# TensorE multiplies a zeroed tile while it waits at the head of each local attention and each gated MLP

## The chip, the cores and the metric

The kernel runs on all 8 cores of one Trainium2 chip, as one program. Each core takes 4 of the 32 sequences of 256 tokens by 128 channels and never talks to another core. The metric is the device time in microseconds of the slowest core; three runs of the kernel before have a median of 604.15 us (601.92 to 605.0).

## The reference, cut to what matters

Four layers follow each other, each between a layernorm ahead and a layernorm behind, with a residual: a token attention, a local-attention transformer of depth 2, a latent attention, and a mixture of experts. The change sits in the second of them:

```python
for l in range(2):                                   # DEPTH
    h = shift_token(x)                               # upper half of the channels, one token later
    q, k, v = split(h @ wqkv[l])                     # 8 heads of 64
    q, k = rotary_xpos(l2norm(q) * qs, l2norm(k) * ksc)
    x = x + local_attention(q, k, v) @ wo[l]         # window 64, looks one window back
    h = layernorm(shift_token(x)) * lg + lb
    a, g = split(h @ w1[l] + b1[l])                  # 341 each
    x = x + (a * gelu(g)) @ w2[l] + b2[l]
```

## The kernel before, in words

The activations of a core stay in SBUF for the whole kernel. The layers run one after the other, each as a block in which every engine has its own instruction list, with all waits written out as semaphore counts; a block begins on an engine once all engines have left the block ahead. `window_attention` (line 1062) is called for layer 0 and 1, `gated_mlp` (line 1630) right behind each.

Within a layer `pipeline` makes steps: in each step an engine works on up to four sequences at once, called `ahead`, `front`, `back` and `done`, each one stage further. The local attention has 4 sequences and so 7 steps; the gated MLP takes sequences in pairs and has 2 pairs and 5 steps. `Seq.first` and `Seq.second` mark sequence 0 and 1.

What TensorE does in a local attention, in its order: in step 0 only the transposes `zT` of sequence 0 (line 1506, out `w_short`). ScalarE copies them shifted into `hT` (lines 1443 and 1444), rounds them to `hT_high` (line 165), and GpSimd makes the rest `hT_low` (line 168; for sequence 1 it is VectorE). In step 1 come the projections of sequence 0, each product as three matmuls by halves (`halves_product`, lines 173 to 175): K (6 matmuls into `w_c`), V (3, and later 3, into `w_short`) and Q (6 into `w_c`, once ScalarE has taken the raw K out), and then `zT` of sequence 1, which waits for VectorE's `w_z_copy` (line 364 in layer 0, 369 in layer 1). In step 2 it projects K of sequence 1, transposes K of sequence 0 (`w_a`), then Q (`w_b`), and makes the scores.

Behind the K projection of sequence 0 ScalarE squares it (line 1384) and copies it raw (line 1375); VectorE reduces the squares (1255), clips (1260), multiplies the cosines (1268) and copies or scales `z_copy` of sequence 1; GpSimd multiplies the sines (1162) and takes a power for the inverse lengths (1175).

In a gated MLP TensorE starts with the transposes `xnT` of pair 0 (line 1841, out `m_x`) and the shift of pair 1 (lines 1820 and 1822, out `m_o`). Behind the transposes ScalarE makes `m_hT` and its high half, VectorE the low half, and then TensorE does 18 matmuls of 512 columns into the two rings `gate_in` and `linear_in` and later the products with `w2` (line 1807).

Constants are set by VectorE in a first block of its own, `set_constants` (line 2568); SyncE issues the first load of `x` in the block behind it.

Of the kernel before, what the change touches and what calls it, by code (L numbers as in the profile page):

```python
# [19 lines left out]
P = 128  # L20
# [125 lines left out]
def wait_apart(nc, eng, c, sem, value, at=0):  # L146


    eng.wait_ge(sem, value)
    nc.vector.tensor_copy(c["carrier"][:, at:at + 1], c["eps"][:, 0:1])  # L150


class Halves:
# [908 lines left out]
def window_attention(nc, n_seq, x, z, w, c, layer, shift, entry, following, leaving_stage, behind):  # L1062
# [15 lines left out]
    with ExitStack() as ctx:  # L1078
# [64 lines left out]
        with nc.Block() as block:  # L1143
# [311 lines left out]
            def _(pe):  # L1455
# [25 lines left out]

                def projected(kind, front):
                    of[kind].wait_free(pe, kind, front)
                    if kind == "K":
                        pe.wait_ge(h_low.sem, h_low.done("h", front))
                    at = "QKV".index(kind) * INNER
                    for t in range(TILES):
                        ins = halves_product(
                            nc, of[kind].bank(kind, front)[:, t * BANK:(t + 1) * BANK],
                            hT_halves.at(slice(None), slice(t * P, (t + 1) * P)),  # L1490
                            w["wqkv_halves"].at(slice(None), layer, slice(at, at + INNER)))
                    ins.then_inc(of[kind].filled.sem, 1)
# [59 lines left out]
                def step(ahead, front, back, done):  # L1552
# [29 lines left out]
                    if back:  # L1582
                        masked(1, back)
                        scores(1, back)
                    if ahead:
                        pe.wait_ge(copied.sem, copied.done("z", ahead))
                        transposed("zT", ahead, [z_copy[:, t] for t in range(TILES)])
# [42 lines left out]
def gated_mlp(nc, n_seq, x, z, w, c, layer, shift, entry, following, next_weights):  # L1630
# [6 lines left out]
    with ExitStack() as ctx:  # L1637
# [27 lines left out]
        with nc.Block() as block:  # L1665
# [133 lines left out]
            def _(pe):  # L1799
# [25 lines left out]

                def step(ahead, front, back, done):
                    if back:
                        pe.wait_ge(h_low.sem, h_low.done("h", back))
                        for n, rows in enumerate(CHUNKS):
                            for name, ring_, at in (("g", gate_in, HID), ("a", linear_in, 0)):  # L1830
# [720 lines left out]
def chip_constants(nc, ctx):  # L2551

    def sb(name, shape, dt=F32):
# [7 lines left out]
        "mask_window": sb("mask_window", [P, SPAN], BF16),  # L2561
        "minus_half": sb("minus_half", [P, 16]),
        "eps": sb("eps", [P, 2 * TILES]),
        "carrier": sb("carrier", [P, 4]),
    }


def set_constants(nc, c):
    with ExitStack() as staging:
        ready = staging.enter_context(nc.semaphore("constants_ready"))  # L2570
        with nc.Block() as block:
            @block.vector
            def _(dve):
                nc.vector.memset(c["minus_half"][:, :], -0.5).then_inc(ready, 1)
                nc.vector.memset(c["eps"][:, :], LN_EPS).then_inc(ready, 1)
                nc.vector.memset(c["shifter"][:, :], 0.0).then_inc(ready, 1)
                dve.wait_ge(ready, 3)

# [250 lines left out]
```

## Time and profile before

| | |
|---|---|
| median of 3 runs | 604.15 us (601.92 to 605.0) |
| the profiled execution, its own time | 604.44 us |
| its span, slowest core (7) | 602.5 us |
| spans of the 8 cores | 593.5 to 602.5 us |
| mean granted TensorE clock of core 7 | 0.925 of full speed |
| TensorE busy | 490.3 us, 81% |
| VectorE, ScalarE, GpSimd busy | 390.9, 361.0, 294.3 us |

The profile is of one execution, and its times count from the first instruction of each core. The time of the execution has 1.9 us more than the span of the slowest core. The granted clock of TensorE is given in shares of 2.4 GHz: 1.00 is 2.4 GHz and 0.50 is 1.2 GHz; a value between them is a stretch that had both. The first local attention begins at about 143 us, the first gated MLP at 245, the second local attention at 265, the second gated MLP at 363, and the latent attention at 384 us, in core 7.

### The profile page before, as it was taken

The page shows a single profiled execution, that of the slowest core. Times are in us where ns is not written, and L with a number is a line of the kernel's source. Part 1 is how long each engine was busy: PE and PEld are TensorE (multiplying, and loading weights), DVE is VectorE, ACT ScalarE, POOL GpSimd, SP SyncE. Part 2 cuts the span into 40 slices and gives each one's busy share as a digit, 9 for nine tenths or more (in the row PEclk, how much of TensorE's full clock was granted, in tenths as well). Part 3 has the DMA queues.
Part 4 walks back from the last instruction along what each step waited for, and adds up shares of the span by engine and source line. Part 5 has one row for each costly group of instructions (what it writes and reads, how often), then busy time and mean ns, then how long its engine had stood idle before and what let it go on. Part 6 is the DMA issues. An engine that isn't in the chain of part 4 may idle for free. (4 is left out here: it accounts for less than half of the span.)

```text
span 602.5 us, 12058 instructions; the slowest of 8 cores (593.5 to 602.5 us)
## 1 busy us (share of the span) xinstructions
PE 490.3 (81%) x4557; PEld 404.7 (67%) x4557; DVE 390.9 (65%) x953; ACT 361.0 (60%) x853; POOL 294.3 (49%) x312
## 2 busy tenths in 40 slices
PE   1688887975679987776799878787989998769995
PEld 1456666654457887654578766666778887669995
DVE  2075767974978765448797655557678677734764
ACT  2367989782577865535778654376857667423441
POOL 2263978764967840158768401442546344511110
PEclk9777989997788988988899999898989999998999
DMA  7400000003200010000000100400000000000000
GB/s 189 127 2 2 3 1 1 3 1 111 70 26 23 8 35 2 1 1 18 19 8 12 35 3 1 130 11 2 2 1 2 2 1 2 1 1 2 10 10 18
DMA packets 14188, 13.50 MB, mean 22 GB/s; under 512 B 4018, under 2 KB 11954, under 8 KB 14002
## 3 DMA queue, kind: packets, MB, share of 16 engines
q1 hardware_dynamic: 14130, 12.72, 7.7%
q8 instruction: 37, 0.61, 0.4%
q14 instruction: 21, 0.17, 0.1%
HBM read 9.02 MB, written 0.52 MB: 16 GB/s over the span
## 5 line engine op out<-in xcount | busy, mean ns | idle before, releaser
L2089 ACT ACTIVATE l_probs<-l_act,l_neg_max 128x256 f32<-128x256 f32 (+1 forms) x128 | 52.0, 425 | 40.3 <-DVE l_neg_max L2023 40.2
L684 POOL TENSOR_TENSOR t_probs<-t_probs,t_neg_max 128x512 f32<-128x512 f32 x48 | 48.8, 1039 | 35.3 <-DVE t_neg_max L759 35.3
L1991 POOL TENSOR_TENSOR l_probs<-l_probs,l_sums 128x512 f32<-128x512 f32 x48 | 49.1, 1041 | 30.3 <-DVE l_sums L2041 30.3
L749 DVE SCALAR_TENSOR_TENSOR t_probs<-t_tanh_qk,token_pack_sb,t_dve 128x512 f32<-128x512 f32 x48 | 33.6, 741 | 42.4 <-ACT t_tanh_qk L865 42.4
L922 PE MATMUL t_act<-t_qk,t_q_kept 32*128 32x256 f32 (+1 forms) x256 | 31.6, 381 | 9.0 <-DVE t_probs L749 8.8
L2444 ACT ACTIVATE e_hT<-e_act 128x512 f32<-128x512 f32 x32 | 19.0, 596 | 30.1 <-PE e_act L175 30.1
L2492 PE MATMUL e_dve<-e_sb,e_hT 128*128 128x128 f32 x248 | 33.9, 281 | 3.2 <-ACT e_hT L2444 3.2
L865 ACT ACTIVATE t_tanh_qk<-t_act,t_inv_beta 128x512 f32<-128x512 f32 x48 | 30.8, 705 | 7.1 <-PE t_act L922 7.1
L1175 POOL TENSOR_TENSOR w_invQ<-w_lengthsQ,minus_half 128x16 f32<-128x16 f32 x8 | 30.2, 3781 | 9.4 <-DVE w_lengthsQ L1260 9.2
L2492 PEld LDWEIGHTS e_dve<-e_sb,e_hT 128*128 128x128 f32 x248 | 31.4, 197 | 3.4 <-ACT e_hT L2444 3.4
L2165 PE MATMUL l_dve<-ident_sb,l_probs 128*128 128x128 f32 x192 | 28.7, 295 | 5.5 <-DVE l_pT L2032 5.2
L922 PEld LDWEIGHTS t_act<-t_qk,t_q_kept 32*128 32x128 f32 x256 | 22.5, 216 | 15.5 <-ACT t_tanh_qk L865 5.7
L2154 PE MATMUL l_act<-l_kT,l_qT 64*128 64x128 f32 (+1 forms) x256 | 27.7, 344 | 6.2 <-ACT l_probs L2089 6.2
L2032 DVE COPY l_pT<-l_dve 128x512 f32<-128x512 f32 x48 | 30.8, 678 | 1.5 <-PE l_dve L2165 1.4
L929 PE MATMUL t_dve<-t_bits,t_left_kept 32*128 32x256 f32 (+1 forms) x256 | 31.6, 383 | 0.0
L2017 DVE TENSOR_TENSOR l_act<-l_act,mask_rows 128x256 f32<-128x256 f32 (+1 forms) x48 | 22.2, 509 | 13.2 <-PE l_act L2154 13.1
L1411 ACT ACTIVATE w_probs<-w_a,w_bias,w_invQ 128x128 f32<-128x128 f32 x64 | 23.3, 469 | 12.3 <-DVE w_bias L1289 12.3
L2023 DVE TENSOR_REDUCE l_neg_max<-l_act 128x2 f32<-128x512 f32 (+1 forms) x48 | 30.6, 679 | 0.0
L2165 PEld LDWEIGHTS l_dve<-ident_sb,l_probs 128*128 128x128 f32 x192 | 22.2, 148 | 12.4 <-DVE l_pT L2032 6.8
L759 DVE TENSOR_REDUCE t_neg_max<-t_probs 128x2 f32<-128x512 f32 (+1 forms) x48 | 30.5, 676 | 0.0
L882 ACT ACTIVATE t_probs<-t_probs 128x512 f32<-128x512 f32 x48 | 28.5, 650 | 2.7 <-POOL t_probs L684 2.7
L1162 POOL TENSOR_TENSOR w_swappedK<-w_rawK,w_table 128x512 f32<-128x512 f32 x16 | 27.2, 1718 | 5.1 <-ACT w_rawK L1375 5.1
(318 smaller groups left out, 1585.6 us busy)
## 6 DMA issues: line engine op xcount, KB each, us to landing
w_v_mid<-w_v SPq DMA_DIRECT2D x16, 130.0 KB, 2.3
wqkv_sb<-L_ffn_wqkv SPq DMA_DIRECT2D x2, 768.0 KB, 8.1
kv_up_sb<-L_attn_w_kv_up SPq DMA_DIRECT2D x1, 1024.0 KB, 5.0
e_sb<-L_ffn_w SPq DMA_DIRECT2D x1, 1024.0 KB, 5.3
e_sb<-L_ffn_w SPq DMA_DIRECT2D x8, 128.0 KB, 5.0
w_sb<-L_ffn_w SPq DMA_DIRECT2D x2, 341.0 KB, 8.0
token_pack_sb<-token_pack SPq DMA_DIRECT2D x1, 560.5 KB, 6.0
x_sb<-x SPq DMA_DIRECT2D x2, 256.0 KB, 5.5
```

The source lines that it names most:

```text
L684: nc.gpsimd.tensor_tensor(p, p, neg_max[:, j, 0:len(gs)].unsqueeze(2) .broadcast_to((P, len(gs), P * (t + 1))), ALU.add).then_inc(shifted. ...
L749: nc.vector.scalar_tensor_tensor(probs[:, j % SLOTS, :], tanh_qk[:, j % TANHS, :], alpha, to_dve.bank("bil" + name, back)[:, :], ALU.mult, ...
L759: nc.vector.tensor_reduce(neg_max[:, j, 0:len(gs)], probs[:, j % SLOTS, :].rearrange("p (h j) -> p h j", h=len(gs)), AX.X, ALU.max, negate ...
L865: nc.scalar.activation(tanh_qk[:, j % TANHS, :], to_act.bank("raw" + name, back)[:, :], ACT.Tanh, scale=inv_beta[:, :])\
L922: ins = nc.tensor.matmul(to_act.bank("raw" + name, back)[:, at], q_kept[u][rows, g, tile], qk[u][rows, 1, 0:width], start=s == 0, stop=last)
L929: nc.tensor.matmul(to_dve.bank("bil" + name, back)[:, at], left_kept[u][rows, g, tile], bits[u][rows, 0:width], start=s == 0, stop=False)
L1991: nc.gpsimd.tensor_tensor(p, p, sums[:, at, 0:len(hs)].unsqueeze(2) .broadcast_to((P, len(hs), P * (t + 1))), ALU.mult).then_inc(divided.s ...
L2023: nc.vector.tensor_reduce(neg_max[:, units.index(name), 0:len(hs)], to_act.bank("s" + name, back)[:, :].rearrange("p (h j) -> p h j", h=le ...
L2032: nc.vector.tensor_copy(pT[:, units.index(name), :], to_dve.bank(job, seq)[:, :])\
L2089: ins = nc.scalar.activation(probs[:, at % SLOTS, s * width:(s + 1) * width], bank[:, s * width:(s + 1) * width], ACT.Exp, bias=neg_max[:, ...
L2165: ins = nc.tensor.transpose(to_dve.bank(job, back)[:, b * P:(b + 1) * P], probs[:, slot, b * P:(b + 1) * P], c["ident"][:, :])
L2492: ins = nc.tensor.matmul(to_dve.bank(job, seq)[:, (e % half) * D:(e % half + 1) * D], hT[:, e % 2, f, t * P:(t + 1) * P], w["e2"][:, e, f, :],
```

## The change

TensorE gets further matmuls at three places, all of one kind: a bf16 tile `blank` of zeros (128 by 512) is multiplied by its own first 128 columns, into a PSUM bank that the next real product will overwrite, with `start` set, so that the values computed stay the same. The places are: ahead of the wait for `hT_low` of the first K projection of a local attention (6 matmuls); ahead of the wait for `z_copy` before `zT` of sequence 0 (2) and of sequence 1 (6); and ahead of the wait for `hT_low` of the first pair in a gated MLP (6). That is 20 for each of the two layers. VectorE fills `blank` once, ahead of the three other constants.

```diff
+def keep_busy(nc, c, out, times):
+
+    for _ in range(times):
+        nc.tensor.matmul(out, c["blank"][:, 0:P], c["blank"][:, :], start=True, stop=True)
...
                 def projected(kind, front):
                     of[kind].wait_free(pe, kind, front)
+                    if kind == "K" and front.first:
+                        keep_busy(nc, c, of[kind].bank(kind, front)[:, 0:BANK], 6)
                     if kind == "K":
                         pe.wait_ge(h_low.sem, h_low.done("h", front))
...
+                    if ahead and (ahead.first or ahead.second):
+                        short.wait_free(pe, "zT", ahead)
+                        keep_busy(nc, c, short.bank("zT", ahead)[:, :], 2 if ahead.first else 6)
                     if ahead:
                         pe.wait_ge(copied.sem, copied.done("z", ahead))
                         transposed("zT", ahead, [z_copy[:, t] for t in range(TILES)])
...
                     if back:
+                        if back.first:
+                            gate_in.wait_free(pe, "g0", back)
+                            keep_busy(nc, c, gate_in.bank("g0", back)[:, :], 6)
                         pe.wait_ge(h_low.sem, h_low.done("h", back))
...
+        "blank": sb("blank", [P, BANK], BF16),
...
             def _(dve):
+                nc.vector.memset(c["blank"][:, :], 0.0).then_inc(ready, 1)
                 nc.vector.memset(c["minus_half"][:, :], -0.5).then_inc(ready, 1)
...
-                dve.wait_ge(ready, 3)
+                dve.wait_ge(ready, 4)
```

## Rows read from the trace of the kernel before

**Rows 1.** All cores: span and mean granted clock.

```profile
core 0: 596.0 us, clock 0.941
...
core 6: 593.6 us, clock 0.946
core 7: 602.5 us, clock 0.925
```

**Rows 2.** Core 7, stretches: PE, PEld, DVE, ACT, POOL busy, clock, DMA share, GB/s.

```profile
143.20:146.70 3.50, 0.66 (x2) 0.29 (x2) 3.10 (x17) 1.14 (x3) 1.41 (x8) 0.50 0.28 66
146.70:149.90 3.20, 3.12 (x7) 2.51 (x8) 0.18 (x1) 0.15 (x1) 2.89 (x6) 0.50 0.94 366
150.00:153.00 3.00, 2.53 (x11) 1.74 (x10) 2.90 (x7) 2.66 (x4) 1.98 (x3) 1.00 0.93 285
268.10:272.70 4.60, 4.52 (x11) 3.56 (x12) 0.40 (x1) 1.56 (x2) 0.02 (x1) 0.50 0.00 0
279.80:282.50 2.70, 2.70 (x6) 2.04 (x7) 2.66 (x3) 0.00 (x0) 2.67 (x2) 0.50 0.00 0
245.00:248.40 3.40, 1.46 (x11) 1.30 (x11) 0.88 (x3) 2.24 (x3) 0.87 (x2) 1.00 0.01 2
```

**Rows 3.** Core 7, head of the first local attention: start, us, engine, line, operation.

```profile
143.98 0.66 PE L1506 MATMUL w_short<-ident_sb,w_z_copy 128*128 128x128 f32 x2 [1.01 <-PEq L638]
...
146.01 0.72 POOL L168 TENSOR_TENSOR w_hT_low<-w_hT,w_hT_high 128x256 fp32r<-128x256 f32 x1 [1.50 <-ACT w_hT_high L165]
...
146.78 0.80 PE L173 MATMUL w_c<-wqkv_high,w_hT_high 128*128 128x512 f32 x1 [2.15 <-POOL w_hT_low L168]
...
149.08 0.63 PE L175 MATMUL w_c<-wqkv_low,w_hT_high 128*128 128x512 f32 x1
...
149.75 1.02 ACT L1384 ACTIVATE w_squaresK<-w_c 128x1024 f32<-128x1024 f32 x1 [3.82 <-PE w_c L175]
...
150.81 1.22 DVE L1255 TENSOR_REDUCE w_lengthsK<-w_squaresK 128x16 f32<-128x1024 f32 x1
```

**Rows 4.** Core 7, the Q projection right behind, and `zT` of sequence 1.

```profile
151.73 0.50 PE L173 MATMUL w_c<-wqkv_high,w_hT_high 128*128 128x512 f32 x1 [0.47 <-ACT w_rawK L1375]
...
153.01 0.40 PE L175 MATMUL w_c<-wqkv_low,w_hT_high 128*128 128x512 f32 x1
155.87 0.44 PE L1506 MATMUL w_short<-ident_sb,w_z_copy 128*128 128x128 f32 x2 [2.46 <-DVE w_z_copy L364]
```

**Rows 5.** Core 7, head of the second local attention, and its `zT` of sequence 1.

```profile
265.58 0.41 PE L1506 MATMUL w_short<-ident_sb,w_z_copy 128*128 128x128 f32 x2 [2.27 <-PEq L1665]
266.14 0.37 ACT L1443 COPY w_hT<-w_short 64x256 f32<-64x256 f32 x1 [3.94 <-POOL h L1151]
268.18 0.79 PE L173 MATMUL w_c<-wqkv_high,w_hT_high 128*128 128x512 f32 x1 [2.19 <-POOL w_hT_low L168]
...
270.47 0.63 PE L175 MATMUL w_c<-wqkv_low,w_hT_high 128*128 128x512 f32 x1
...
277.00 0.44 PE L1506 MATMUL w_short<-ident_sb,w_z_copy 128*128 128x128 f32 x2 [2.22 <-DVE w_z_copy L369]
```

**Rows 6.** Core 7, TensorE at the head of the first gated MLP.

```profile
245.45 0.63 PE L1841 MATMUL m_x<-ident_sb,m_xn 128*128 128x128 f32 x4 [0.85 <-PEq L1143]
...
248.40 0.50 PE L173 MATMUL m_g<-m_hT_high,w_high 128*128 128x512 f32 x1 [1.49 <-DVE m_hT_low L168]
```

**Rows 7.** Core 7, the matmuls of bf16 masks, by line: ns min/median/max; then two of them.

```profile
L1463 PE MATMUL w_a<-w_masks,ident_bf x16: 379/379/379, 165.5 to 343.2; 128*128 128x512 bf16 x16
...
165.45 0.59 PE L1463 MATMUL w_a<-w_masks,ident_bf 128*128 128x512 bf16 x2
```

**Rows 8.** Core 7, step 2 of the first local attention on TensorE and VectorE.

```profile
158.67 0.79 PE L173 MATMUL w_c<-wqkv_high,w_hT_high 128*128 128x512 f32 x1 [2.36 <-ACT w_rawQ L1375]
...
158.43 1.23 DVE L1339 TENSOR_TENSOR w_turnedK<-w_turnedK,w_invK 128x1024 f32<-128x1024 f32 x1 [0.40 <-POOL w_invK L1175]
...
163.24 1.23 DVE L1277 TENSOR_TENSOR w_turnedQ<-w_turnedQ,w_swappedQ 128x1024 f32<-128x1024 f32 x1
...
164.52 1.10 PE L1506 MATMUL w_b<-ident_sb,w_turnedQ 128*128 128x128 f32 x8 [0.33 <-DVE w_turnedQ L1277]
```

**Rows 9.** Core 7, the constants and the first load.

```profile
0.92 0.27 DVE L2576 MEMSET shifter<- 128x256 f32 x1
...
1.70 0.44 SPq L2545 DMA_DIRECT2D x_sb<-x  x1
```

**Rows 10.** Core 0: first `zT` and first `xnT`.

```profile
139.74 0.66 PE L1506 MATMUL w_short<-ident_sb,w_z_copy 128*128 128x128 f32 x2 [1.01 <-PEq L638]
...
237.61 0.63 PE L1841 MATMUL m_x<-ident_sb,m_xn 128*128 128x128 f32 x4 [0.85 <-PEq L1143]
```

## The prediction, made before the changed kernel ran

> **What bounds the kernel now.** I read the cores first, then the busy times, then stretches of granted clock, and then the order of the instructions around each of the places of the change. The spans of the cores differ by 9 us, and the slowest has the lowest mean clock [rows 1]. TensorE is the busiest engine of the page (81%), but that is an average. Around the heads of the local attention it is not short of work to do but waits, and two things count there: how long the operands of the next product take to come, and at which clock that product then runs.
>
> The stretches show the second. From the beginning of the first local attention TensorE has only the two transposes to do, and its clock is 0.50, 1.2 GHz; it stays there while the K projection runs without a gap, and only behind that is it 1.00, 2.4 GHz. The second local attention is alike, and so is the K projection of sequence 1 in its step 2. The head of the gated MLP ran at 1.00 [rows 2]. What the low clock costs is read from two products of one shape: the first K projection lasts from 146.78 to 149.71 us, 2.93 us [rows 3]; the Q projection behind it, at the full clock, from 151.73 to 153.41, 1.68 us [rows 4]. So 1.25 us hang on the clock for each six matmuls of 512 columns.
>
> Is the K projection of sequence 0 on the path? Yes: ScalarE waited 3.82 us for it, and VectorE starts on the squares right behind ScalarE [rows 3]; with an empty pipeline nothing else is there to do, and all of step 1 hangs on it.
>
> Is the K projection of sequence 1 on the path? It runs in 1.2 GHz too, from 158.67. But VectorE works from 158.43 to 164.47 without waiting for it, and TensorE's next product that counts, the transposes of Q, waits for VectorE [rows 8]. I hold that one hidden.
>
> **The change part by part.** First the price of a filler. The trace has bf16 matmuls of the same form, 128x512: 379 ns each, and two of them take 0.59 us, so each adds 0.21 us at 2.4 GHz [rows 7]. No row has one at 1.2 GHz. The spacing of the 512-column K matmuls there bounds it: five spacings from 146.78 to 149.08, 0.46 us [rows 3], or half the speed of the row, 0.42. I take 0.43. Two fillers are thus 0.43 or 0.86 us, six are 1.3 or 2.6 us.
>
> *The two fillers ahead of zT of sequence 0.* The operand is there already: TensorE waits for nothing but the beginning of the block (its releaser is its own queue) [rows 3, 5]. So nothing hides them. In the first local attention the clock is low: +0.86 us on zT. In the second it was still high when zT ran: zT comes 0.43 us later, of which ScalarE feels about 0.28, since it was held by GpSimd's clearing of `h` until 266.14 while zT ended at 265.99 [rows 5]. Queued behind them are only those transposes, and for these wait ScalarE's copies, the low half on GpSimd and the K projection.
>
> *The six ahead of K.* They fill the wait between zT and K, 2.15 us and 2.19 us [rows 3, 5]. At 2.4 GHz they fit (1.3). At 1.2 GHz they take 2.6 and stick out by 0.4. For K of the first local attention: if the clock is low all through, it starts 0.86 + about 0.25 = 1.1 us later, with an end up to 1.1 later. If the fillers bring the clock up before K starts, K is ready at 147.63 and takes 1.68: it ends at 149.3, 0.4 earlier. The rows show the rise only after TensorE had worked densely for a stretch [rows 2], and the change makes that dense stretch begin at 143.98 instead of 146.78; whether the rise comes before K I can't read from one execution. Bounds -0.4 and +1.1; I take the middle, +0.3. For the second: operands +0.28, the fillers at low clock until about 268.9, so +0.7 if the clock stays low; with a high clock 268.46 + 1.68 = 270.1 against 271.1, -1.0. The head there begins at the high clock, so the good end is a little nearer: I take -0.2.
>
> A rule bears on this. The Trainium skill ("TensorE: Matmul & The Clock Gate", Part 1, on the HAM clock gate) says that the throttled state is the default and activity releases it. By that rule the fillers would release it before K in both layers, and the two terms would be -0.4 and -1.0. The rows agree as to the direction, since the clock rose behind dense work, and leave the moment open.
>
> *The six ahead of zT of sequence 1.* They stand behind Q, which ends at 153.41; zT starts at 155.87 and waited 2.46 us for VectorE, 2.22 in the second [rows 4, 5]. At the full clock that these stretches have, 1.3 us are hidden. The added wait for the free bank is for V's first tile, copied out long before. They could hold the clock up for K of sequence 1; I cost that at nothing since that product is hidden [rows 8]. If that cover were gone, it would be 1.25 us each. Term 0, bounds 0 and -1.25 for each layer.
>
> *The six of the gated MLP.* TensorE waits 1.49 us for the low half [rows 6]; six fillers at the full clock need 1.3. Hidden, term 0; and nothing to gain, since the clock was 1.00 there [rows 2]. At a low clock, 2.6 - 1.49 = +1.1 for each of the two.
>
> *The constant.* VectorE's fill of `blank` comes in the very first block, and SyncE's load of `x` starts only behind it. 256 f32 elements took 0.27 us [rows 9]; 512 bf16 take from half of that (bytes at twice the pace) to twice it: 0.13 to 0.54. It shifts everything: +0.3.
>
> The sum: +0.3 (constant) +0.3 (first attention) -0.2 (second) + 0 + 0 = +0.4 us, against the profiled execution's own 604.44 us (602.5 span and 1.9 around it): 604.8. That execution lies 0.3 above the median of the three runs, so for a median I say 604.5.
>
> **The rivals.**
>
> *No change of the clock, only the fillers' cost.* The release comes as late as before, relative to K. Then +1.1 and +0.7 and the constant's 0.3: 604.15 + 2.1 = 606.2. For it: in the first attention the clock had fallen before the block began, and the two transposes did not raise it [rows 2]. Against it: the dense stretch begins 2.8 us earlier. 20%. This is also the case in which the change doesn't do what it says.
>
> *Faster: all K projections at 2.4 GHz, and the second one counts.* Four times 1.25 = 5.0 saved, less the unhidden fillers (0.86 + 0.28) and the constant 0.3: 604.15 - 3.6 = 600.6. For it: TensorE's list has K of sequence 1 ahead of the transposes of K of sequence 0. Against it: VectorE doesn't wait there [rows 8]. A relative of it has the same size: core 0 takes 97.87 us from its first zT to its first xnT [rows 10], core 7 101.47 [rows 3, 6]; if the shift of the work against the chip's clock decisions spared the slow cores that, it would be 3.6 less. 15%.
>
> *Slower: fillers at 1.2 GHz where they now seem hidden.* If TensorE enters the gated MLPs at the low clock, its fillers outlast the wait by 1.1 us each; with +1.1 and +0.7 in the attentions, the constant at 0.54, that is +4.5, 608.7. It decides from the point at which the clock at 246.9 is 0.50. Against it: the row has 1.00 [rows 2]. The other way round of the relative above (other cores drawn into the slow tail) is of the same size. 13%.
>
> **How the numbers follow.** My forecast, 604.5, has 52%; its own range is 602.8 to 606. The first rival, 606.2, is still within 0.5% of the median; 0.5% or 3.0 us is about what a measurement of this kernel can tell from no change, as three runs of the kernel before lie 3.1 us apart. So no change has 52 + 20 = 72%, faster 15% and slower 13%. The range leaves out a part of each outer case: 601.6 to 607.0.
>
> **What would show it.** In the changed kernel's trace: fillers of about 0.21 us (or 0.43 at 0.50) each; the first zT 0.43 to 0.86 us behind the beginning of its block; the wait of TensorE for `w_hT_low` gone or a few tenths; the K projection of sequence 0 at 1.7 instead of 2.9 us, where the clock came up; 11 to 12 us between the first and the second zT, as before (155.87 - 143.98 = 11.9 and 277.00 - 265.58 = 11.4), less or more by tenths; no idle time of TensorE that hangs on the fillers in the gated MLP; the first DMA at 1.8 to 2.2 instead of 1.70. I would be wrong if step 2 became shorter with a fast K projection of sequence 1, if the gated MLPs began at 0.50, or if the spans moved by more than 3 us with these rows unchanged, which would be the clock elsewhere.

## The result: 606.53 us, slower by 0.37%

| | kernel before | changed kernel |
|---|---|---|
| median of 20 executions each, on the same chip | 604.66 us | 606.53 us |
| lowest | 601.56 us | 604.66 us |
| mean span of a core | 596.9 to 598.0 us | 600.76 us |
| profiled execution: own time, span of the slowest core | 604.44, 602.5 us | 605.84, 604.1 us |

The ratio of the times is 1.0037 with a 95% interval of 1.0020 to 1.0054. In some executions of every kernel, such as the one of 621.44 us, cores of one die have a lower granted clock and take longer: the ratios, the mean spans and the medians of the experiments leave these out, and the counts of stages leave out the profile of experiment 12, which is of such an execution. The time lies in the predicted range and within 0.5% of the kernel before, but the interval does not reach 1: this is a small loss and not nothing. The third row is the finer measure used below. It averages the spans of all eight cores over the executions, with an error of 0.2 to 0.8 us. The two ends for the kernel before are those of the three sets of runs beside the experiments, so in that row the two kernels did not run side by side.

The cores of the changed kernel's profile (to be held against [rows 1]) and TensorE's busy time on its page:

```profile
core 0: 594.2 us, clock 0.952
...
core 5: 603.6 us, clock 0.942
core 6: 604.1 us, clock 0.942
core 7: 597.4 us, clock 0.944
```

```profile
PE 495.1 (82%) x4571; PEld 405.7 (67%) x4597; DVE 390.6 (65%) x954; ACT 361.3 (60%) x853; POOL 294.5 (49%) x312
```

No core stands out; the cores still differ by 10 us. TensorE is busier by a point, which says nothing of the time. So I cut the span of each core into stages. Marks are the first `zT` of a local attention, the first transposes for `m_x` of the gated MLP behind it, the first `l_act` of the latent attention and the first `e_act` of the last part. The lengths in us, from the starts of those instructions on all eight cores:

| stage | before, mean (range) | changed, mean (range) |
|---|---|---|
| first attention | 99.40 (97.77 to 101.51) | 100.77 (99.01 to 101.42) |
| first MLP, up to the next `zT` | 20.13 (20.11 to 20.14) | 20.65 (20.55 to 20.84) |
| second attention | 97.58 (97.12 to 97.72) | 97.12 (96.90 to 97.22) |
| second MLP | 20.66 | 20.66 |
| latent attention | 151.97 (151.5 to 154.1) | 152.26 (151.4 to 154.6) |
| sum | 389.74 | 391.46 |

The sum grew by 1.7 us. Two more terms stand ahead of the first `zT` and so in no stage: the start moved by 0.24 us (experiment 1), and the pair of fillers before the first `zT` takes 0.81 us (below). Together that is 2.8 us. In these two executions the mean span of a core rose by 2.9 us (596.8 to 599.8), and by 2.8 to 3.9 in the means of the table. The metric, the slowest core, rose by only 1.9. The first `zT` came 1.25 us later in the mean of the cores, which the two terms account for within its scatter: its place varies by 7 us between the cores of one execution of the kernel before [rows 3, 10]. The stages are of one execution each, and the 2.8 is a sum over their means.

The values of a stage are few. In the kernel before the first attention takes 97.8 to 98.5 us on five cores and 101.3 to 101.5 on three; in the changed one it is 99.0 on one core and 100.5 to 101.4 on seven. Here is core 6 of the changed kernel at its head (TensorE: start, us, engine, line, operation), to be read against [rows 3]:

```profile
142.06 0.63 PE L156 MATMUL w_short<-blank 128*128 128x512 bf16 x1 [1.39 <-PEq L644]
142.49 0.63 PE L1514 MATMUL w_short<-ident_sb,w_z_copy 128*128 128x128 f32 x2
142.92 2.31 PE L156 MATMUL w_c<-blank 128*128 128x512 bf16 x6
145.27 0.50 PE L179 MATMUL w_c<-wqkv_high,w_hT_high 128*128 128x512 f32 x1
...
146.54 0.39 PE L181 MATMUL w_c<-wqkv_low,w_hT_high 128*128 128x512 f32 x1
...
148.95 0.50 PE L179 MATMUL w_c<-wqkv_high,w_hT_high 128*128 128x512 f32 x1 [0.62 <-ACT w_rawK L1381]
...
150.45 1.47 PE L156 MATMUL w_short<-blank 128*128 128x512 bf16 x6
154.30 0.44 PE L1514 MATMUL w_short<-ident_sb,w_z_copy 128*128 128x128 f32 x2 [2.38 <-DVE w_z_copy L370]
```

A filler costs 0.43 us at 1.2 GHz (142.06 to 142.49). The record of the first of the two is missing on this core; core 1 has both:

```profile
140.30 1.01 PE L156 MATMUL w_short<-blank 128*128 128x512 bf16 x2 [1.01 <-PEq L644]
141.11 0.63 PE L1514 MATMUL w_short<-ident_sb,w_z_copy 128*128 128x128 f32 x2
```

The pair hides behind nothing: `zT` comes 0.81 us (141.11 - 140.30) behind the place that it had before, on every core. The six before K close the gap and bring the clock up in time. K's first product starts right behind them and K lasts 1.66 us (145.27 to 146.54 + 0.39) instead of 2.93 (1.66 or 1.67 on cores 1, 4, 5 and 6, 1.98 on core 0, 2.70 on cores 2, 3 and 7); it ends 4.44 us behind `zT` instead of 5.73. And yet the second `zT` comes 11.8 us behind the first, 0.1 sooner than the 11.9 before. The next two fences show why: VectorE and GpSimd of the same core, then VectorE and GpSimd of core 7 of the kernel before.

```profile
144.49 0.72 POOL L174 TENSOR_TENSOR w_hT_low<-w_hT,w_hT_high 128x256 fp32r<-128x256 f32 x1 [2.28 <-ACT w_hT_high L171]
...
147.61 0.73 POOL L517 TENSOR_TENSOR x_sb<-x_sb,t_yn 128x256 f32<-128x256 f32 x1
...
148.48 0.49 DVE L360 BATCH_NORM_STATS2 w_stats<-x_sb 128x6 f32<-128x128 f32 x2 [4.33 <-POOL x_sb L517]
...
149.22 1.19 DVE L1261 TENSOR_REDUCE w_lengthsK<-w_squaresK 128x16 f32<-128x1024 f32 x1
```

```profile
149.17 0.73 POOL L511 TENSOR_TENSOR x_sb<-x_sb,t_yn 128x256 f32<-128x256 f32 x1
...
150.03 0.49 DVE L354 BATCH_NORM_STATS2 w_stats<-x_sb 128x6 f32<-128x128 f32 x2 [3.15 <-POOL x_sb L511]
```

VectorE is held not by K but by GpSimd's residual of the token layer. The reduction of K's squares starts 6.73 us behind `zT` on the one core (149.22 - 142.49) and 6.83 on the other (150.81 - 143.98, [rows 3]). The wait is shown at an instruction ahead of the reduction in VectorE's list, `w_stats`; I had read ScalarE's wait for K alone. The residual stands behind `w_hT_low` in GpSimd's list, so it hangs on `zT` too, and moves with it by the 0.81 us of the pair; it ends 5.85 us behind `zT` here (148.34 - 142.49) and 5.92 in core 7 of the kernel before (149.90 - 143.98). The 0.1 is no gain of K either: cores 2 and 7 have the same 11.8 us with K at 2.70, and experiment 4 has it on every core with K at 2.93.

In the second attention no such work stands behind K. Again TensorE of core 6:

```profile
264.22 0.63 PE L156 MATMUL w_short<-blank 128*128 128x512 bf16 x1 [2.54 <-PEq L1676]
264.65 0.63 PE L1514 MATMUL w_short<-ident_sb,w_z_copy 128*128 128x128 f32 x2
265.08 2.66 PE L156 MATMUL w_c<-blank 128*128 128x512 bf16 x6
267.43 0.54 PE L179 MATMUL w_c<-wqkv_high,w_hT_high 128*128 128x512 f32 x1
...
275.03 0.44 PE L1514 MATMUL w_short<-ident_sb,w_z_copy 128*128 128x128 f32 x2 [0.89 <-DVE w_z_copy L375]
```

The second `zT` comes 10.4 us behind the first on this core and 10.6 on most, against 11.4 in [rows 5]: 0.8 gained, and 0.88 in the mean of the cores. K lasts 1.68 to 1.99 us on all eight. The pair gives part of it back, 0.42 to 0.71 us and 0.52 in the mean: it is what the first MLP, up to the next `zT`, has more in the table.

Then the clock itself: stretches of three kernels (us, busy of PE, PEld, DVE, ACT, POOL, granted clock, DMA share, GB/s). First core 6 of the changed kernel:

```profile
145.30:148.00 2.70, 2.70 (x12) 2.14 (x12) 0.00 (x0) 1.03 (x2) 2.39 (x5) 1.00 0.98 329
233.40:240.20 6.80, 5.65 (x50) 5.16 (x49) 3.02 (x14) 1.50 (x2) 1.21 (x2) 0.50 0.01 2
245.60:249.00 3.40, 3.20 (x15) 2.09 (x14) 2.85 (x13) 2.28 (x3) 0.29 (x2) 1.00 0.00 0
417.70:424.50 6.80, 6.15 (x38) 5.08 (x40) 3.89 (x11) 4.57 (x16) 2.73 (x3) 0.50 0.00 0
```

Core 2 of the kernel before, the same places of its work (91.2 us behind its first `zT`, and 36 us into the latent attention):

```profile
230.10:236.90 6.80, 4.54 (x58) 3.70 (x55) 2.62 (x11) 2.08 (x3) 1.21 (x2) 1.00 0.01 2
411.70:418.50 6.80, 6.80 (x66) 5.42 (x67) 3.51 (x9) 5.96 (x18) 2.86 (x4) 1.00 0.00 0
```

The first row of core 6 is K at full clock, and the third is the head of the first MLP, to which experiment 4 comes back. The second is the last step of the first attention, and it is the long form: 6.8 us at 1.2 GHz in a place where core 2 has 2.4 GHz. This one stretch makes 101.3 us of 98.45. It isn't peculiar to this core: in the 13 profiles counted below, 41 of the 42 long first attentions have a fall of the clock that begins 90.3 to 91.9 us behind the first `zT`, and none of the 62 others has one at 90 to 92. The fourth is the same thing in the latent attention: 154.6 us where core 2 has 151.5. So tenths of a microsecond decided where the clock fell, and such a fall in a busy stretch went with 3 us more.

### The profile page after: what moved, and what is told of

It reads as the page before. It is cut to its first block and busy times, and to the rows that moved or that the text cites. A ratio compares the mean times of both kernels' runs of the same rounds, so it can differ in the third digit from the quotient of the medians.

```text
span 604.1 us, 12113 instructions; the slowest of 8 cores (594.2 to 604.1 us)
## 1 busy us (share of the span) xinstructions
PE 495.1 (82%) x4571; PEld 405.7 (67%) x4597; DVE 390.6 (65%) x954; ACT 361.3 (60%) x853; POOL 294.5 (49%) x312
## 5 line engine op out<-in xcount | busy, mean ns | idle before, releaser
L928 PE MATMUL t_act<-t_qk,t_q_kept 32*128 32x256 f32 (+1 forms) x256 | 29.9, 364 | 8.4 <-DVE t_probs L755 7.8
L928 PEld LDWEIGHTS t_act<-t_qk,t_q_kept 32*128 32x128 f32 x256 | 21.1, 200 | 14.9 <-ACT t_tanh_qk L871 5.3
L935 PE MATMUL t_dve<-t_bits,t_left_kept 32*128 32x256 f32 (+1 forms) x256 | 29.9, 365 | 0.0
```

What stands on the lines that cost most here:

```text
L928: ins = nc.tensor.matmul(to_act.bank("raw" + name, back)[:, at], q_kept[u][rows, g, tile], qk[u][rows, 1, 0:width], start=s == 0, stop=last)
```

## The experiments

Twelve kernels ran, in three sets (experiments 1 to 4, 5 to 8, 9 to 12), each set on one chip with the kernel before beside it. The kernel before has medians of 603.5, 604.7 and 603.8 us in the three sets, and mean spans of a core of 596.87, 598.01 and 596.93 us. In the second set only four or five executions of each kernel count, and ten of the kernel before. "Long" means a first attention of 100.5 us or more.

### 1. The constant alone

`blank` is allocated and filled by VectorE, and no filler is issued.

```diff
-                    if kind == "K" and front.first:
-                        keep_busy(...)
...
-                    if ahead and (ahead.first or ahead.second):
-                        short.wait_free(pe, "zT", ahead)
-                        keep_busy(...)
...
-                        if back.first:
-                            gate_in.wait_free(pe, "g0", back)
-                            keep_busy(...)
```

> Only the zeroed tile and its fill are added to the kernel before; no filler matmul. Theory A (each part adds its own price): the first load starts 0.24 us later and everything with it, so the mean span over cores and runs rises by 0.2 to 0.3 us, ratio 1.0004, not to be told from 1. Rival B (the later start moves the work against TensorE's clock decisions and so costs far more than itself): the ratio is 1.003 or more, and the first local attention, from its first zT to the first xnT, takes 101 us on most cores instead of on three of eight.

Measured: 605.4 us, ratio 1.0039 (1.0017 to 1.0061), mean span 599.35 +- 0.34, 2.5 us more than the kernel before. That is as large a loss as the whole change has, with none of its matmuls. The fill took 0.27 us and the first DMA came 0.24 later than in [rows 9]:

```profile
0.86 0.27 DVE L2581 MEMSET blank<- 128x256 uint32 x1 [0.86 <-PEq L2832]
...
1.95 0.44 SPq L2551 DMA_DIRECT2D x_sb<-x  x1
```

The other 2.2 us aren't at the start. The first attention is long on 3 of 8 cores, as before. The second takes 97.9 to 98.0 instead of 97.65 on five cores, and the latent attention 154.6 on four cores. I had thought of the start's delay; experiments 5 to 7 look for the real cause.

### 2. Without the pair

```diff
-                    if ahead and (ahead.first or ahead.second):
+                    if ahead and ahead.second:
                         short.wait_free(pe, "zT", ahead)
-                        keep_busy(nc, c, short.bank("zT", ahead)[:, :], 2 if ahead.first else 6)
+                        keep_busy(nc, c, short.bank("zT", ahead)[:, :], 6)
```

> The changed kernel without the two fillers ahead of zT of sequence 0; the other 18 per layer stay. Theory A: the unhidden 0.81 us (first attention) and 0.44 us (second) go away, while the K projection keeps most of its gain, so this version is about 1 us faster than the changed kernel: ratio to the kernel before about 1.001 to 1.002. The second zT comes 10.6 us behind the first in the second attention. Rival C (the two are what makes the clock come up before K): the second zT comes 11.2 to 11.4 us behind the first as in the kernel before, and the ratio stays at 1.0037.

Measured: 606.3 us, ratio 1.0065 (1.0033 to 1.0098), mean span 599.84 +- 0.33. I had expected 1.001 to 1.002, so this is a miss. Three of the ten executions took 608.9 to 611.4 us; the other seven alone would still give 1.0037. The mechanism that I tested came out: the second `zT` of the second attention comes 10.7 us behind the first, so K runs fast without the pair too, and the pair isn't needed for it. In the first attention K lasts 1.7 to 1.9 us on seven cores (2.3 on the eighth), and yet the second `zT` stays at 11.9 us on five: the faster K gains nothing there. The first attention is long on one core only. But the second attention is now *longer*, 98.6 us on six cores, for the clock falls inside its tail (on core 0 at 348.0 us, 89 us behind its first `zT`, for 3.4 us); and the latent attention takes 154 on five.

### 3. The six before K alone

The edit of experiment 1 for the other two places, with the K line kept.

> Only the six fillers ahead of the first K projection of each attention (and the constant). Theory A: like the version without the pair, ratio 1.000 to 1.002, because the fillers ahead of the second zT and in the gated MLPs are hidden and change nothing; second attention from zT to xnT 97.2 us instead of 97.65. Rival D (the fillers ahead of the second zT or in the gated MLPs cost or gain by themselves): a difference of over 1 us to the version without the pair.

Measured: 605.1 us, ratio 1.0032 (0.9997 to 1.0068), mean span 598.99 +- 0.47. The attentions are those of experiment 2: second `zT` at 10.7 to 10.8 and second attention 98.6 to 98.8 on six cores, latent 154.1 to 154.6 on five. So the gain of K and the loss behind it both belong to the six before K. One stage differs: the first MLP takes 21.0 and 21.2 us on two cores here, where experiment 2, with the fillers of the MLP, has 20.1 on all eight. The next experiment shows why.

### 4. The pair alone

The edit of experiment 1, with the middle place kept as

```diff
+                    if ahead and ahead.first:
                         short.wait_free(pe, "zT", ahead)
+                        keep_busy(nc, c, short.bank("zT", ahead)[:, :], 2)
```

> Only the two fillers ahead of zT of sequence 0 in each attention (and the constant). Theory A: the whole price and no gain: +0.8 and +0.3 to 0.4 us and the constant 0.24, ratio 1.002 to 1.0025, K projection of sequence 0 at 2.9 us as before. Rival C (the two matter for the clock): K at 1.7 us on some cores.

Measured: 606.5 us, ratio 1.0050 (1.0019 to 1.0082), mean span 600.90 +- 0.35, 4.0 more than the kernel before. Theory A had the ratio at 1.002 to 1.0025, too low by half. K lasts 2.93 us on all eight cores in both attentions, so the pair alone doesn't bring the clock up, as theory A said. TensorE of core 6:

```profile
142.03 0.63 PE L1512 MATMUL w_short<-ident_sb,w_z_copy 128*128 128x128 f32 x2
144.81 0.79 PE L179 MATMUL w_c<-wqkv_high,w_hT_high 128*128 128x512 f32 x1 [2.15 <-POOL w_hT_low L174]
...
147.11 0.63 PE L181 MATMUL w_c<-wqkv_low,w_hT_high 128*128 128x512 f32 x1
...
153.85 0.45 PE L1512 MATMUL w_short<-ident_sb,w_z_copy 128*128 128x128 f32 x2 [2.44 <-DVE w_z_copy L370]
```

The second `zT` comes 11.8 us behind the first, as in the changed kernel, where K lasts 1.66 us. The first attention is long on all eight cores, 101.1 to 101.5 us. The first MLP, with the pair at its end, takes 21.6 on six. There the clock falls just as it begins. TensorE of core 6 in this kernel and in the changed one, then this kernel's stretch:

```profile
246.33 0.50 PE L179 MATMUL m_g<-m_hT_high,w_high 128*128 128x512 f32 x1 [1.49 <-DVE m_hT_low L174]
246.66 0.59 PE L180 MATMUL m_g<-m_hT_high,w_low 128*128 128x512 f32 x1
247.05 0.63 PE L181 MATMUL m_g<-m_hT_low,w_high 128*128 128x512 f32 x1
```

```profile
243.81 0.63 PE L1855 MATMUL m_x<-ident_sb,m_xn 128*128 128x128 f32 x4 [0.85 <-PEq L1149]
...
245.32 1.24 PE L156 MATMUL m_g<-blank 128*128 128x512 bf16 x5
246.76 0.50 PE L179 MATMUL m_g<-m_hT_high,w_high 128*128 128x512 f32 x1 [0.20 <-DVE m_hT_low L174]
```

```profile
246.70:250.10 3.40, 3.40 (x10) 2.62 (x9) 2.48 (x13) 0.77 (x2) 1.21 (x2) 0.50 0.00 0
```

Both cores come out of a long first attention. Without the fillers of the MLP TensorE waits 1.49 us and then works at 1.2 GHz for 3.4 us; with them it waits 0.20 and the clock stays up. That is 21.6 us against 20.55 to 20.84 on the cores of the changed kernel, so those six are worth 0.8 to 1.0 us to a core that comes in where the clock falls, and they cost nothing. Over the 13 profiles the clock falls at the head of the first MLP on 17 of the 64 cores without these fillers and on none of the 40 with them.

### 5. The same addresses, no fill

Experiment 1 without the fill and its place in the wait: only the allocation stands.

```diff
         "blank": sb("blank", [P, BANK], BF16),
...
-                nc.vector.memset(c["blank"][:, :], 0.0).then_inc(ready, 1)
```

> The kernel before with the zeroed tile's place reserved (1 KB per partition, so that all later tiles move) and nothing filled. Theory S (the constant costs because VectorE's instruction list is one longer, which puts a 0.22 us stop ahead of one copy late in the second local attention and moves the latent attention against the clock): nothing of it here, mean span of the cores 596.9 as before (0.3 either way), second attention 97.65 us on most cores and latent attention 151.5. Rival M (the moved addresses): mean span about 2.5 us above the kernel before, as in the run with the constant.

Measured: 604.4 us, ratio 1.0006 (0.9971 to 1.0042), mean span 597.39 +- 0.46 against 598.01 +- 0.49. The loss of experiment 1 is not one of addresses.

### 6. The fill on GpSimd

```diff
+            @block.gpsimd
+            def _(pool):
+                nc.gpsimd.memset(c["blank"][:, :], 0.0).then_inc(ready, 1)
...
-                nc.vector.memset(c["blank"][:, :], 0.0).then_inc(ready, 1)
```

> Only the constant, filled by GpSimd instead of VectorE; no filler matmul. Theory S: VectorE's list is as before, so the copy of w_pT at about 342 us starts without the 0.22 us, the mean span is back within 0.5 us of the kernel before. Rival T (the time that the fill takes at the start): the same only if GpSimd's fill is hidden beside VectorE's, else +0.3. Rival M: +2.5.

Measured: 605.6 us, ratio 1.0030 (0.9994 to 1.0065), mean span 598.39 +- 0.38 against 598.01. The ratio of the slowest cores is unclear; the mean span and the stages (second attention 97.4 to 97.7, latent 151.4 to 152.3) show no loss. The fill is slower there, but hidden, and the first DMA comes 0.06 us later than in [rows 9]:

```profile
0.74 0.52 POOL L2581 MEMSET blank<- 128x512 bf16 x1 [0.29 <-POOLq L2835]
...
1.76 0.44 SPq L2551 DMA_DIRECT2D x_sb<-x  x1
```

### 7. One more instruction on VectorE, and nothing else

The kernel before, with a fill of a tile that is written anew before each use.

```diff
                 nc.vector.memset(c["minus_half"][:, :], -0.5).then_inc(ready, 1)
+                nc.vector.memset(c["carrier"][:, :], LN_EPS).then_inc(ready, 1)
...
-                dve.wait_ge(ready, 3)
+                dve.wait_ge(ready, 4)
```

> The kernel before with one more tiny fill (4 columns of a scratch tile, some 0.03 to 0.06 us) on VectorE in the first block; no zeroed tile, no address moved, the start hardly later. Theory S: the 0.22 us stop ahead of w_pT is there and the mean span is up by 1 to 2.5 us, though this fill itself is worth 0.05. Rivals M and T: mean span as before, at 596.9 to 597.1.

Measured: 606.8 us, ratio 1.0035 (0.9994 to 1.0076), mean span 600.23 +- 0.48 (of four executions) against 598.01 +- 0.49: 2.2 us more. The ratio alone would be unclear; the mean span isn't. The fill takes 0.06 us and moves the first DMA by 0.02. What it changes is 340 us later. VectorE of core 2 in this kernel, and of core 2 in the kernel before:

```profile
345.32 0.17 DVE L1289 TENSOR_TENSOR w_bias<-w_top,w_invQ 128x8 f32<-128x8 f32 x1
345.71 1.22 DVE L1346 COPY w_pT<-w_a 128x1024 f32<-128x1024 f32 x1 [0.22 <-issue]
```

```profile
342.58 0.17 DVE L1289 TENSOR_TENSOR w_bias<-w_top,w_invQ 128x8 f32<-128x8 f32 x1
342.67 1.22 DVE L1346 COPY w_pT<-w_a 128x1024 f32<-128x1024 f32 x1
```

Between the same two instructions there is a stop of 0.22 us with no releaser. It stands on all 48 cores of the six profiles with one more fill on VectorE (the changed kernel, experiments 1 to 4 and 7), and on none of the 64 of the eight others. The second attention ends 0.3 us later through it (97.97 instead of 97.67), and the latent attention takes 154.6 us on six of eight cores, with this stretch on core 6:

```profile
411.70:418.50 6.80, 6.23 (x38) 5.17 (x40) 3.81 (x11) 4.49 (x15) 2.72 (x3) 0.50 0.00 0
```

On core 2 of the kernel before the same stretch had 1.00 (above). Of the kernels without any filler matmul, those with the stop (experiments 1 and 7) have a latent attention of 154.6 us on 10 of 16 cores, and those without it (the kernel before, experiments 5 and 6) on none of 24. What is shown is that one more instruction in VectorE's list brings the stop, and in these two kernels the loss of 2.2 to 2.5 us. That the loss comes by way of the stop and the latent attention is read from the stages; what makes the stop itself isn't shown.

### 8. The whole change, with the fill on GpSimd

> The whole change with the constant filled by GpSimd. Theory S with the price of the pair: the pair puts the first attention into its 101.4 us length on nearly all cores and that stays, so mean span about 599.5 to 600.5, some tenths to 1 us below the changed kernel; ratio 1.002 to 1.004. If the constant alone were the loss: ratio 1.000 or below.

The edit is that of experiment 6, on the changed kernel. Measured: 605.5 us, ratio 1.0025 (0.9981 to 1.0070), mean span 600.19 +- 0.46, 2.2 more than the kernel before. All eight cores have a long first attention (100.51 to 101.32). Behind it everything is good: second attention 96.6 to 96.9, 0.9 less than before, and latent 151.5 to 151.7 on every core. The loss that is left is the first attention's long form and the pair's time ahead of each attention. Against the changed kernel the fill on GpSimd saves 0.65 us in the sum of the stages (390.81 against 391.46), where experiment 1 had lost 2.1 to the kernel before (391.83 against 389.74): the losses of the two parts don't add up.

### 9. Experiment 8 without the pair

> The change without its two unhidden fillers and with the constant filled by GpSimd: 6 ahead of the first K, 6 ahead of zT of sequence 1, 6 in each gated MLP. My theory (the pair costs by moving the first attention into its long form, the constant by VectorE's 0.22 us stop and what it does to the latent attention): first attention 98.4 us on most cores, none of the 0.22 us, second zT of the second attention at 10.6 to 10.8, mean span 597 to 598 and ratio 0.998 to 1.001. Rival (the K gain is given back in the same attention whatever else is done): second attention 98.6 us although its second zT comes 0.7 us sooner, latent attention not 151.5; ratio 1.002 to 1.004.

Measured: 604.7 us, ratio 1.0023 (0.9986 to 1.0061), mean span 599.08 +- 0.72 against 596.93. Four cores have a long first attention where I had expected 98.4 on most, so half of my theory missed. The rival's half came: the second attention takes 99.4 us on six cores, since the clock falls in its tail (on core 1 at 352.3, 89 us behind its first `zT`, for 6.8 us). What K gained (0.7 us, second `zT` at 10.7) was given back more than twice over in this stage. But the latent attention takes 149.8 to 149.9 us on five cores, and the two stages together are 249.3 us in the mean, 0.2 below the 249.5 of the kernel before. So a stage's length says little without that of the next.

### 10. Fillers in the tail as well

Experiment 9 with fillers in the last step of each attention, where TensorE waits for `yT0` and again before `attended(1)`.

```diff
+                        if done.last:
+                            short.wait_free(pe, "yT0", done)
+                            keep_busy(nc, c, short.bank("yT0", done)[:, :], 4)
...
+                        if done.last:
+                            of["Y1"].wait_free(pe, "Y1", done)
+                            keep_busy(nc, c, of["Y1"].bank("Y1", done)[:, 0:BANK], 5)
```

> The same with fillers also in the last step of each attention, 4 ahead of the transposes of the first half of y and 5 ahead of the second half's product with the values, where TensorE waits about 1.0 and 1.15 us. Theory (the long form of the first attention, 101.4 instead of 98.4 us, is a fall of the clock just there): no core has a first attention over 99 us and no fall at 91 us behind its first zT; mean span 1 us below the version without them; ratio 0.995 to 0.999. Rival (the fall comes from something else, or returns elsewhere): still 101 on some cores, or the latent attention longer by as much.

Measured: 601.8 us, ratio 0.9980 (0.9946 to 1.0013), mean span 596.54 +- 0.77 against 596.93. The lowest of all, but not distinguishable from the kernel before. No first attention is long (98.5 to 99.7), and no core has a fall at 91 us, as the theory said, though six are over the 99 us that I had expected at most; the second attention takes 96.4 to 97.1. TensorE of core 3 in the last step, and its clock:

```profile
234.45 1.03 PE L156 MATMUL w_short<-blank 128*128 128x512 bf16 x4
235.64 0.66 PE L1514 MATMUL w_short<-ident_sb,w_y 128*128 128x128 f32 x4 [0.16 <-DVE w_y L1306]
236.13 1.04 PE L1514 MATMUL w_c<-ident_sb,w_probs 128*128 128x128 f32 x8
237.01 1.24 PE L156 MATMUL w_b<-blank 128*128 128x512 bf16 x5
```

```profile
235.50:242.30 6.80, 5.92 (x65) 4.65 (x66) 3.38 (x17) 2.09 (x3) 1.21 (x2) 1.00 0.01 2
```

TensorE waits 0.16 us behind the fillers, and the stretch is at 1.00 where the changed kernel has 0.50.

### 11. The tail's fillers alone

The kernel before with the two edits of experiment 10 and the fill on GpSimd.

> The kernel before with only the tail fillers (4 and 5 in the last step of each attention), the constant filled by GpSimd. Theory: 98.4 us for the first attention on all cores instead of five of eight, so mean span 1 us below the kernel before, unless the latent attention gives it back; ratio 0.996 to 1.000. Rival: 1.000 to 1.003.

Measured: 602.8 us, ratio 0.9994 (0.9965 to 1.0023), mean span 596.87 +- 0.26 against 596.93. No core has a long first attention here either (96.7 to 99.7), so over experiments 10 and 11 none of 16 cores has. But three cores enter the first MLP at a falling clock and take 21.0 to 21.2 us there, and the mean span doesn't move, where I had expected 1 us less. The fillers of the tail and those of the MLP belong together; with them experiment 10 has 20.1 on all.

### 12. And ten more in the first step

Experiment 10 with

```diff
+                        if back.first:
+                            of["Y0"].wait_free(pe, "Y0", back)
+                            keep_busy(nc, c, of["Y0"].bank("Y0", back)[:, 0:BANK], 10)
```

ahead of the first `attended(0)`.

> All of the version with the tail, and 10 fillers more in each attention ahead of the first product of probabilities and values, a wait of 2.5 us behind which the clock is at 1.2 GHz for 6.8 us while TensorE works without a pause. Theory (low clock costs only where TensorE has no pause; there it does): the attentions shorten by 2 to 3 us each, mean span 593 to 595, ratio 0.990 to 0.995. Rival (the fillers run at the low clock, stick out and only move the fall): 1.000 or above.

Measured: 604.8 us, ratio 1.0019 (0.9990 to 1.0048), mean span 598.71 +- 0.28, 2.2 more than experiment 10. My theory was wrong. TensorE of core 2 in the profile of this run:

```profile
176.34 3.59 PE L156 MATMUL w_a<-blank 128*128 128x512 bf16 x9 [2.84 <-DVE w_pT L1352]
179.72 1.46 PE L1536 MATMUL w_a<-w_v,w_pT 128*128 128x65 f32 x10
```

TensorE waits 2.84 us for the copy into `w_pT`, and only then the fillers begin (nine of the ten have a record), 3.4 us of work with the operand already there. Their bank `w_a` is the one that this copy reads, so the wait for the free bank is the same wait. The fourth `zT` comes 51.3 us behind the first instead of 50.1. A filler must find its bank free while the operand is still on its way.

## Why the prediction came out as it did

**The time: in the range, 2.0 us above the value.** 604.5 was said and 606.53 measured. The case that I gave 52%, 602.8 to 606, doesn't hold it; the next, "only the fillers' cost" at 606.2, has the number but not the mechanism, since the K projections did run at 2.4 GHz, on four cores in the first attention and nearly so on all eight in the second. The sum of the prediction was +0.4 us and the measured change is +1.9 on the slowest core and 2.8 to 3.9 in the mean span. That the time still lies within 0.5% is partly luck.

**The constant: size right, consequence missed.** +0.3 was said, 0.24 measured at the first DMA. What I said was all it did was not: one more instruction in VectorE's list gives a stop of 0.22 us late in the second attention, and 2.2 to 2.5 us in the mean span of a core (experiments 1, 7; not 5, 6). In the changed kernel it weighs less, 0.65 us in the sum of the stages against experiment 8.

**The first attention: the step "all of step 1 hangs on it" failed, and the term of +0.3 was mis-sized.** This is the largest error. The pair cost 0.81 us on every core, as worked out (0.86). The fillers did release the clock before K, fully on cores 1, 4, 5 and 6, and too late for most of it on cores 2, 3 and 7 (2.70 us). The Trainium skill ("TensorE: Matmul & The Clock Gate", Part 1, on the clock gate) says that the throttled state is the default and that activity releases it, and these four cores agree: K lasts 1.66 us behind a row of fillers, against 2.93 on every core of every kernel without the six. But VectorE hung on the residual of the token layer too, and of the gain nothing was left (experiments 2 and 4). So up to the second `zT` the term is about +0.7 us: 0.81 ahead of the first `zT`, less the 0.1. And the stage as a whole grew by 1.4 us in the mean, with the 0.81 ahead of it 2.2. The profiles say how: 23 of the 24 cores with the pair and without tail fillers (the changed kernel, experiments 4 and 8) have a long first attention, against 19 of 64 without both (the kernel before and experiments 1, 2, 3, 5, 6, 7, 9), and 0 of 16 with tail fillers and without those of experiment 12. The rival "other cores drawn into the slow tail" named exactly this and had a share of 13%. It happened, at 3 us a core. Core 7, the slowest of the profile before, had the long form already [rows 1, 2], which fits that the slowest core shows less of it (1.9 us) than the mean does (2.8 to 3.9).

The clock records of the traces say more on the pair. Around the head of the first attention there is a fall too, and what counts is how far ahead of the first `zT` it begins. On the 88 cores without tail fillers, it begins 0.67 to 1.81 us ahead of `zT` on 33, and all 33 are long. It begins 0.12 to 0.60 us ahead on 40, of which only 5 are long, all of them with a second `zT` at 12.6 us or later instead of 11.9. It begins 2.5 to 3.4 us ahead on 9, none of them long; on the other 6 the clock was low long before. The pair moves `zT` by 0.81 us, and 21 of its 24 cores are among the 33. No experiment moved `zT` in this way without a filler, so this is read from the traces and not tested.

**The second attention: the mechanism right, the size by 0.3 too good.** -0.2 was said. The head gained 0.88 in the mean and the pair took 0.52 ahead of it, so up to the second `zT` the term is -0.36. With the stop of 0.22 us near its end, the first MLP and the second attention together changed by +0.06 (20.65 + 97.12 against 20.13 + 97.58), which is inside the bounds; in experiment 8, which lacks the stop, by -0.25 (20.76 + 96.70).

**The six before the second `zT`: right.** Hidden: TensorE waits 2.38 us behind them for `z_copy` in the first attention and 0.89 in the second. They hardly bring the clock up for K of sequence 1 in the first attention: it lasts 2.93 us on six cores, as before. On cores 2 and 7 it lasts 2.4 us, and the transposes of Q behind it start 20.5 us behind `zT` all the same, so it is off the path, as [rows 8] had it. The second attention says the same: K of sequence 1 lasts 2.4 to 2.5 us on six cores of experiment 2, which has these fillers, and 2.93 in experiment 3, which lacks them, and both take 98.6 us.

**The six of the gated MLP: hidden, as said, but "nothing to gain" was wrong.** I had read the clock there on core 7 of one execution [rows 2, 6]. In that execution it fell there on no core; in others, and with the pair above all, it does, and then the six save about 1 us (experiments 3, 4 and 11 against 2, 10 and the changed kernel).

**What I had not reckoned with: that a stage's gain is given back by the same clock.** In experiments 2, 3 and 9 the head of the second attention gains 0.7 us, and its end comes 1.0 to 1.8 later than before, since the last step now lies across a fall. The latent attention moves in the same way between 149.9, 151.5 and 154.6, up in experiments 2 and 3 and down in 9.

**Still open.** Why one instruction more on VectorE brings a stop of 0.22 us with no releaser; why the fall in the tail of the first attention hangs on where the one at its head begins, and why it comes 90.3 to 91.9 us behind the first `zT` on the long cores; and why the ratio of experiment 6 is 1.0030 when its mean span and stages show no loss. Experiment 10's stages sum to 1.8 us less than those of the kernel before, and its mean span is lower by only 0.4, with an error of 0.8. A single placement of the fill and the fillers that would beat the kernel before for certain wasn't found.

## What to carry to other kernels

In this kernel, matmuls that only keep the clock up paid where they stood ahead of a wait longer than they are and the clock would have fallen there otherwise. Two put where the operand is ready cost their full time, and brought most cores a fall worth 3 us as well. Before you cost a faster product, list everything its consumer waits for, and everything that stands ahead of it in its engine's list, not only the releaser that the profile names. And read the granted clock of all cores at the end of each stage, for tenths gained at its head can be lost there several times over, and sometimes come back in the next.

## What the runs showed of the hardware that I had not expected

- Stage lengths come in a few values. Of 104 first attentions (13 profiles, 8 cores each) 38 took 97.7 to 98.5 us, 22 took 99.0 to 99.9 and 33 took 101.1 to 101.6; of the latent attentions 47 took 151.4 to 151.7, 24 took 153.9 to 154.6 and 12 took 149.8 to 150.1. Between two values lies a fall of the clock of 3.4 or 6.8 us: a first attention of 99.2 us has one of 3.4 us at 74.5 us behind its `zT`, which the 98.4 lack, and the long ones have one of 6.8 us at about 91.
- One instruction of 0.06 us on VectorE at 0.84 us came with a stop of 0.22 us at 345 us on all cores and 2.2 us more in the mean span (experiment 7).
- Fill of 128 x 512 bf16: 0.27 us on VectorE, which writes it as 256 words of 32 bits, and 0.52 us on GpSimd; the second is cheaper here, as it runs beside VectorE's fills.
- A bf16 filler of 512 columns adds 0.43 us at 1.2 GHz (142.06 to 142.49) and 0.21 at 2.4 GHz [rows 7]; six at full clock ran 1.47 us.
- A clock that falls 0.67 to 1.81 us ahead of the first `zT` of an attention went with 3 us more at its end, 91 us later, on all of 33 cores; where it fell 0.12 to 0.60 us ahead, on 5 of 40.
